# Patches loaded as halves of the partitions, and the end of the convolution layer in parts of 16 patches

**Profile.** One profiled execution on the slowest core, in us unless ns is written; L12 is line 12 of the kernel. 1 busy time (PEld: TensorE's weight loads), 2 busy tenths in 40 slices (PEclk: granted clock), 3 DMA queues, 4 the chain that ended last, 5 costly groups with the idle time before them and its releaser, 6 DMA issues. The chain is left out here.

```text
span 2489.9 us, 65559 instructions; the slowest of 8 cores (2464.4 to 2489.9 us)
## 1 busy us (share of the span) xinstructions
PE 2044.1 (82%) x27084; PEld 1428.1 (57%) x27084; DVE 1827.2 (73%) x3784; ACT 1423.3 (57%) x1993; POOL 617.0 (25%) x1555
## 2 busy tenths in 40 slices
PE   2899999999999999567575889888899988875766
PEld 2899999999999855367362332333332332265644
DVE  3777777777777347564756799999999998765555
ACT  3777777777777322154332576776777776535423
POOL 3777777777777200010000000000000000000000
PEclk9999999999999999788687899999999999987778
DMA  9999888888888412550314000103131305762142
GB/s 277 260 257 251 260 262 258 255 253 251 256 258 265 164 68 102 169 190 29 115 64 155 1 21 13 68 5 135 38 104 45 106 30 196 243 197 103 40 139 102
DMA packets 148984, 373.77 MB, mean 150 GB/s; under 512 B 14288, under 2 KB 27216, under 8 KB 144720
## 3 DMA queue, kind: packets, MB, share of 16 engines
q1 hardware_dynamic: 141776, 357.00, 46.0%
q10 hardware_dynamic: 6912, 12.59, 1.3%
HBM read 306.18 MB, written 63.36 MB: 148 GB/s over the span
## 5 line engine op out<-in xcount | busy, mean ns | idle before, releaser
L316 ACT ACTIVATE stat_y<-stat_conv_ps,stat_rstd 128x384 f32<-128x384 f32 x512 | 493.8, 970 | 211.3 <-PE stat_conv_ps L342 199.5
L342 PE MATMUL stat_conv_ps<-stat_patches,held 128*64 128x64 f32 x12288 | 495.9, 224 | 33.1 <-issue 27.3
L342 PEld LDWEIGHTS stat_conv_ps<-stat_patches,held 128*64 128x64 f32 x12288 | 473.3, 139 | 40.2 <-issue 33.9
L359 PE MATMUL stat_gram_ps<-stat_y 128*64 128x193 f32 x2048 | 420.4, 329 | 3.6 <-issue 3.2
L360 PE MATMUL stat_gram_ps<-stat_y 128*64 128x129 f32 x2048 | 371.0, 275 | 0.2
L453 DVE BATCH_NORM_STATS2 stat_raw<-stat_patches 128x6 f32<-128x192 f32 x1024 | 290.1, 346 | 29.3 <-DMA stat_patches<-patches 28.9
L295 POOL TENSOR_TENSOR stat_rstd<-stat_var,stat_half 64x4 f32<-64x4 f32 x256 | 303.9, 1187 | 18.2
L479 DVE TENSOR_SCALAR stat_patches<-stat_patches,stat_group 128x384 f32<-128x384 f32 x768 | 305.1, 454 | 0.0
L361 PE MATMUL stat_gram_ps<-stat_y 128*64 128x65 f32 x2048 | 286.5, 221 | 5.9 <-issue 5.9
L361 PEld LDWEIGHTS stat_gram_ps<-stat_y 128*64 128x64 f32 x2048 | 253.2, 137 | 7.2 <-issue 6.9
L359 PEld LDWEIGHTS stat_gram_ps<-stat_y 128*64 128x64 f32 x2048 | 240.3, 138 | 5.0 <-issue 4.5
(11 more groups left out here) (330 smaller groups left out, 4232.2 us busy)
## 6 DMA issues: line engine op xcount, KB each, us to landing
stat_patches<-patches SPq DMA_DIRECT2D x512, 384.0 KB, 4.6
held<-after SPq DMA_DIRECT2D x20, 768.0 KB, 8.3
held<-after SPq DMA_DIRECT2D x5, 3072.0 KB, 13.6
f_again<-after SPq DMA_DIRECT2D x16, 768.0 KB, 5.9
after<-wkv_h ACTq DMA_DIRECT2D x48, 256.0 KB, 2.0
wkv_h_again<-after SPq DMA_DIRECT2D x14, 768.0 KB, 7.9
held<-L_toeplitz SPq DMA_DIRECT2D x1, 6144.0 KB, 24.8
held<-x SPq DMA_DIRECT2D x3, 2048.0 KB, 17.9
```

Of the source, the lines that this page charges most:

```text
L316: act.activation(to, of, ACT.Identity, scale=deviations(s, j)).then_inc(read_act, 1)
L342: ins = pe.matmul(conv_ps[64 * image:64 * image + 64, b % BANKS, PATCHES * c:PATCHES * (c + 1)], toeplitz[:, CHUNK * (s % CHUNKS) + GROUP ...
L359: pe.matmul(bank[0:64, 0:CH + 1], here[:, 0:B3], here, start=first, stop=final, skip_group_check=True)
```

**Starting point.**

| | before |
|---|---|
| time, median of 3 | 2489.32 us (2486.09 to 2494.95) |
| the profiled execution | 2491.7 us |
| span of its slowest core | 2489.9 us (cores 2464.4 to 2489.9) |
| TensorE busy in the span | 2044.1 us (82%) |
| VectorE busy | 1827.2 us (73%) |
| ScalarE busy | 1423.3 us (57%) |
| GpSimd busy | 617.0 us (25%) |
| DMA, mean rate | 150 GB/s, 373.77 MB |

**Reference program.**

```python
def _L0_conv_ref(x, dw_w, pw_w, gamma, beta):
    ...
    h = jax.nn.relu(x)
    y = lax.conv_general_dilated(h, dw_w, window_strides=(STRIDE, STRIDE), padding=((PAD, PAD), (PAD, PAD)), rhs_dilation=(DILATION, DILATION), dimension_numbers=('NCHW', 'OIHW', 'NCHW'), feature_group_count=C_IN)
    z = jnp.einsum('nchw,oc->nohw', y, pw_w)
    mean = jnp.mean(z, axis=(0, 2, 3), keepdims=True)
    var = jnp.var(z, axis=(0, 2, 3), keepdims=True)
    zhat = (z - mean) * lax.rsqrt(var + BN_EPS)
    return zhat * gamma[None, :, None, None] + beta[None, :, None, None]
...
x = x + _L0_conv_ref(_gn(x), L0_conv_dw_w, L0_conv_pw_w, L0_conv_gamma, L0_conv_beta)
```

**Modification.** A transfer of patches now fills one half of the 128 partitions with both jobs' rows (6,144 bytes each), where it filled all partitions with one job's rows (3,072 bytes each). The layer's end works in parts of 16 patches: six groups of transposes for a part, each copied whole by ScalarE, and then three units, one for each tile of 128 output rows, of products with 512 columns. The last 64 channels of eight patches stand in partitions 0 to 63 and those of the other eight in 64 to 127, so their products take 64 rows of the array each and write different banks; the weights for them are loaded twice over. The first six groups of transposes stand ahead of the moments. The second pair of own images is done tile by tile, with each tile stored when it is ready; GpSimd adds the constant to its rows, and VectorE takes each unit's statistics right behind it.

```diff
-        patches = sb("patches", [P, BUFFERS, JOBS, IMAGES, GROUP, PATCHES])
+        patches = sb("patches", [P, BUFFERS, IMAGES, CHUNK, PATCHES])
...
+        SIXTEEN = 16
+        PARTS = PATCHES // SIXTEEN
+        TURNS = 6
+        ALL_TURNS = own * PARTS * TURNS
+        IN_TURN = (0, 2, 1)
+        UNITS = [(k, t) for k in range(PARTS) for t in IN_TURN] + [(k, t) for t in IN_TURN for k in range(PARTS, own * PARTS)]
+
+        def turned_half(k):
+
+            if k == 0:
+                return before_turned
+            q, part = divmod(k - 1, PARTS)
+            return y[:, q, SIXTEEN * part:SIXTEEN * (part + 1), :].rearrange("p n c -> p (n c)")
+
+        def turned_columns(k, kind, image):
+            return turned_half(k)[:, 1024 * kind + 512 * image:1024 * kind + 512 * image + 512]
+
+        def turn_bank(n):
+            return turn_ps if n % 2 == 0 else mix_ps
+
+        def z_bank(u, half):
+            return gram_ps[:, half, :] if u % 3 == 2 else conv_ps[:, 2 * (u % 3) + half, :]
+
+        def sublattice(k, t):
+
+            q, part = divmod(k, PARTS)
+            return own_x[q][t].rearrange("p (h a w b) -> p a b h w", a=2, w=SIDE // 2, b=2)[:, part // 2, part % 2]
...
         def arrived(eng, s):
-            eng.wait_ge(patches_in[s % BUFFERS], 16 * JOBS * (s // BUFFERS + 1))
+            eng.wait_ge(patches_in[s % BUFFERS], 16 * HALVES * (s // BUFFERS + 1))
...
-            def load_patches(s, j):
-                sp.dma_start(patches[:, s % BUFFERS, j], chunks[s // CHUNKS, s % CHUNKS][:, j]).then_inc(patches_in[s % BUFFERS], 16)
+            def load_patches(s, h):
+                rows = slice(P // HALVES * h, P // HALVES * (h + 1))
+                sp.dma_start(patches[rows, s % BUFFERS], chunks[s // CHUNKS, s % CHUNKS][rows]).then_inc(patches_in[s % BUFFERS], 16)
...
-                for j in range(JOBS):
-
-                    sp.wait_ge(conv_made, JOBS * (s - BUFFERS) + j + 1)
-                    load_patches(s, j)
+                for h in range(HALVES):
+
+                    sp.wait_ge(conv_made, JOBS * (s - BUFFERS + 1) + h)
+                    load_patches(s, h)
...
-            for q in range(own):
-                sp.wait_ge(combined, TILES * PARTS * (q + 1))
-                for t in range(TILES):
-                    sp.dma_start(out_rows[q, t], own_x[q][t]).then_inc(stored, 16)
+            sp.wait_ge(combined, 2 * TILES * PARTS)
+            for t in range(TILES):
+                sp.dma_start(out_rows[0, t], own_x[0][t]).then_inc(stored, 16)
+            for n, t in enumerate(IN_TURN):
+                sp.wait_ge(combined, 2 * (TILES + n + 1) * PARTS)
+                sp.dma_start(out_rows[1, t], own_x[1][t]).then_inc(stored, 16)
...
+            pool.wait_ge(last, 9)
+            for t in IN_TURN:
+                pool.wait_ge(own_in[1][t], 16)
+                pool.tensor_scalar(own_x[1][t], own_x[1][t], cols[:, 1, t:t + 1], None, ALU.add).then_inc(based_pool, 1)
...
+            for n in range(ALL_TURNS):
+                k, m = divmod(n, TURNS)
+                act.wait_ge(turned, n + 1)
+                to = turned_half(k)[:, 1024 * (m // 2):1024 * (m // 2 + 1)].rearrange("p (i r w) -> p i r w", i=IMAGES, r=32)
+                act.activation(to[:, :, :, 8 * (m % 2):8 * (m % 2) + 8],
+                               turn_bank(n)[:, :].rearrange("p (i r w) -> p i r w", i=IMAGES, r=32), ACT.Copy).then_inc(turned_read, 1)
...
+            def turn(n):
+
+                k, m = divmod(n, TURNS)
+                q, part = divmod(k, PARTS)
+                if n >= 2:
+                    pe.wait_ge(turned_read, n - 1)
+                kind, first = m // 2, 4 * (m % 2)
+                to = turn_bank(n)[:, :].rearrange("p (i r j b) -> p i b r j", i=IMAGES, r=32, j=4)
+                for j in range(4):
+                    at = SIXTEEN * part + first + j
+                    if kind < 2:
+                        ins = pe.transpose(to[:, :, :, :, j], y[:, q, at + 8 * kind, 0:P], ident)
+                    else:
+                        pe.transpose(to[:, :, :, :, j], y[:, q, at + 8, B3:CH], ident)
+                        ins = pe.transpose(to[0:64, :, :, :, j], y[:, q, at, 2 * B3:CH], ident)
+                ins.then_inc(turned, 1)
+
             pe.wait_ge(weights_in, 16 * len(weights))
+            pe.wait_ge(copied, DOUBLES)
+            for n in range(TURNS):
+                turn(n)
+
             pe.wait_ge(last, 1)
...
+            def pointwise(u, turns):
+
+                k, t = UNITS[u]
+                pe.wait_ge(turned_read, TURNS * (k + 1))
+                if u == 2:
+                    pe.wait_ge(tail_steps, 2)
+                if u >= 3:
+                    pe.wait_ge(combined, 2 * (u - 2))
+                if t == 1:
+                    parts_of = ((0, slice(0, 64), slice(P, CH)), (1, slice(64, 128), slice(0, B3)))
+                else:
+                    parts_of = ((t // 2, slice(0, P), slice(0, P) if t == 0 else slice(B3, CH)),)
+                for half in range(2):
+                    for image, to, cols_of in parts_of:
+                        rows = slice(64 * half, 64 * half + 64)
+                        pe.matmul(z_bank(u, half)[to], weights_cc[rows, cols_of], turned_columns(k, 2, image)[rows],
+                                  start=True, stop=False, skip_group_check=True)
+                for half in range(2):
+                    for image, to, cols_of in parts_of:
+                        ins = pe.matmul(z_bank(u, half)[to], weights_ab[:, cols_of], turned_columns(k, half, image),
+                                        start=False, stop=True, skip_group_check=True)
                 ins.then_inc(z_made, 1)
...
+                for n in turns:
+                    turn(n)
...
+                upto = min(ALL_TURNS, 8 + 3 * (u + 1))
+                pointwise(u, range(issued, upto))
+                issued = upto
...
+            def see_own(u):
+                k, t = UNITS[u]
                 q, part = divmod(k, PARTS)
...
+                dve.wait_ge(combined, 2 * (u + 1))
+                for part_of in range(2):
+                    dve.bn_stats(raw_x[:, q, t, 2 * part + part_of, :], sublattice(k, t)[:, 16 * part_of:16 * part_of + 16, :]).then_inc(own_seen, 1)
+
+            for u, (k, t) in enumerate(UNITS):
+                q = k // PARTS
+                if k == 0:
+                    dve.wait_ge(own_in[0][t], 16)
+                    dve.tensor_scalar(own_x[0][t], own_x[0][t], cols[:, 1, t:t + 1], None, ALU.add).then_inc(based, 1)
+                    dve.wait_ge(based, u + 1)
+                if k == PARTS:
+                    dve.wait_ge(based_pool, IN_TURN.index(t) + 1)
+                dve.wait_ge(z_made, u + 1)
+                for part_of in range(2):
+                    to = sublattice(k, t)[:, :, 16 * part_of:16 * part_of + 16]
+                    dve.scalar_tensor_tensor(out=to, in0=z_bank(u, part_of).rearrange("p (h w) -> p h w", w=16), scalar=cols[:, 0, t:t + 1],
+                                             in1=to, op0=ALU.mult, op1=ALU.add).then_inc(combined, 1)
...
+                if u:
+                    see_own(u - 1)
+            see_own(len(UNITS) - 1)
```

More of the change, by code:

```diff
@@ L119, in convolution_layer @@
     DOUBLES = STEPS // 2
+    HALVES = 2
     B3 = CH // 3
@@ L153, in convolution_layer @@
         raw_x = sb("raw_x", [P, own, TILES, 8, 6])
-        spare = patches[:, :, :, :, :, :].rearrange("p b j i c n -> p (b j i c n)")
+        spare = patches[:, :, :, :, :].rearrange("p b i c n -> p (b i c n)")
         y_before = y[:, 0, :, :].rearrange("p n c -> p (n c)")
         own_x = [[x[:, t, :] for t in range(TILES)],
-                 [spare[:, 0:TOKENS], y_before[:, 0:TOKENS], y_before[:, TOKENS:2 * TOKENS]]]
+                 [spare[:, 0:TOKENS], y_before[:, TOKENS:2 * TOKENS], y_before[:, 0:TOKENS]]]
         at = TOKENS
-        weights_ab, weights_bc, weights_ac, product, corner_product = (spare[:, at + n * COLS:at + (n + 1) * COLS] for n in range(5))
-        at += 5 * COLS
+        weights_ab, weights_bc, weights_ac, weights_cc, product, corner_product = (
+            spare[:, at + n * COLS:at + (n + 1) * COLS] for n in range(6))
+        at += 6 * COLS
         gram_sb, corner_sb, ident = spare[:, at:at + 129], spare[:, at + 129:at + 194], spare[:, at + 256:at + 384]
         at += 384
-        turned_ab, turned_bc = (spare[:, at + 1024 * n:at + 1024 * n + 1024].rearrange("p (k n) -> p k n", k=2) for n in range(2))
+        before_turned = spare[:, at:at + 3072]
         conv_ps = ps("conv_ps", [P, BANKS, 512])
@@ L177, in convolution_layer @@
         normalised_act, normalised_dve = sem("normalised_act"), sem("normalised_dve")
-        conv_made, read_dve, read_act, gram_made = sem("conv_made"), sem("read_dve"), sem("read_act"), sem("gram_made")
+        conv_made, based_pool, read_act, gram_made = sem("conv_made"), sem("based_pool"), sem("read_act"), sem("gram_made")
```

(61 more changed lines are left out.)

**Estimate beforehand.** The prediction took TensorE to bound both the patch stage and the layer's end. With 0 for the patch stage and about 53 us less at the end, it forecast 2436 us, range 2412 to 2468.

**Effect.** The edit cost 2.2% of the run time.

The changed kernel takes 2541.03 us (median of 4, 2539.58 to 2549.82) against 2487.98 us before: the ratio is 1.0215, with a 95% interval of 1.0184 to 1.0246. It is slower by about 53 us, clear of the noise. The profiled execution's spans run from 2528.0 to 2538.3 us, and TensorE's mean granted clock is 0.926 to 0.933, as before (0.924 to 0.930).

A forecast was written before the change was run, and what follows sets the result against it.

The forecast's parts named there:

- The patch stage: First layer's patch stage: taken as bound by TensorE, VectorE waiting 0.8 us in 700 for patches; change put at 0.
- The way to the other side: Patch loads into one half of the partitions at three quarters of 286 GB/s: 150 us more, about 2586 us; slower given 0.14.
- Seven buffers let both halves be filled at once: Patch loads: the argument against slower transfers into halves, with no size of its own.
- the sum: First layer: 0 for the patch stage plus the end's savings, less some loss to later moments; about 53 us less.
- The end of the layer: From last gram sum to next layer's first load, 181.3 us, bound by TensorE: about 53 us less, about 30 without overlap.
- the terms: Layer's end: units 107 us for 144; six turns ahead of moments; statistics and two stores leave, 21.3 us becoming about 11.
- the 24 units: Layer's end, 512-column work: 14 units of 5.3 us and ten of 3.3, 107 us in place of 144.
- in each part: Layer's end before the change: VectorE waited 2.62 us for TensorE in each of 25 parts, 4.50 us each.
- The 64-row halves overlapped: Layer's end: four shared-array products cost about 1.05 us if halves run at once; otherwise a unit costs 4.2 us.

**Why the prediction was wrong.**

The main cause of the measured outcome: each load of patches was made to end in one contiguous half of the 128 partitions, and such loads move about 228 GB/s with the DMA engines at 0.98, where loads across all partitions had moved 257 GB/s at 0.90 and had kept just ahead of TensorE. A step went from 3.10 to 3.52 us, and the patch stage grew by 109.1 us in the mean over the cores. That is why the kernel took 2541 us where 2436 was forecast. With the loads sent to even and odd partitions instead, everything else kept, 97.3 of those microseconds went and the kernel took 2450.4 us, on a chip where the kernel before took 2505. One transfer to all 128 partitions, in the same long rows, moved 246 to 255 GB/s at 0.78 to 0.81, so the length of the rows is not the cause.

- **The patch stage, forecast at no change, took 109.1 us more.** This is the step that failed. The prediction read that VectorE waited 0.8 us in 700 for patches and concluded that "rows of twice the length on half as many partitions therefore have nothing to give back". The wait shows that faster loads would gain nothing. It doesn't show how far loads may slow before they count. The margin stood beside it: 257 GB/s at a DMA share of 0.90, so at most 286, and more than a tenth less would hold TensorE up. The transfers into halves moved 228 GB/s at 0.98, at most 233, nearly a fifth less. With the changed loads alone, and the old end, the kernel took 2598.8 us in its one execution.
- **The way to the other side was named, and given 0.14.** The prediction had a transfer into half of the partitions move at three quarters of 286 GB/s, 3.66 us a step and 2586 us in all; measured were 3.52 us and 2541 us. So its mechanism was right, and its rate a little too low. The Trainium skill, "SBUF — State Buffer", in its section on the DMA port swizzle, puts the ceiling for 64 contiguous partitions at about 218 GB/s, since these partitions lie behind half of the ports. The trace agrees in kind and not in size: the cores moved 224 to 230 GB/s, somewhat above that. By the port formula of that section of the Trainium skill, alternate partitions reach all ports. The run with even and odd partitions agrees, with 249 to 261 GB/s.
- **"Seven buffers let both halves be filled at once" was the argument against it, and it fell.** A load began every 1.76 us (398 in 700 us) and took 6.3 us to land, so three or four, of both halves, were under way at a time, and the rate stayed near 228 GB/s. The Trainium skill, "SBUF — State Buffer", in its section "Can I just issue two DMAs to hit both halves?", says that two such transfers serialise. The trace agrees: with both halves under way the rate was nowhere near twice 218 GB/s.
- **A second price was not in the sum: the later release.** The changed waits ask for each load one convolution job later. In a kernel with the old form of the loads and only these later waits, the last gram sum came 12.7 to 16.5 us later (857.8 us, against 845.1 and 841.3 in two kernels with the earlier waits), and VectorE waited 27.6 us for patches. That is enough for the 14.4 us that alternate partitions left.
- **The end of the layer, forecast at 53 us less, gave 55.2.** The two are close, and the terms were about right: 97.9 us from VectorE's first combination of a product with the input to its last, where the sum had 107 for the 24 units, and 9.6 us behind the last, where it had about 11. That VectorE waited 2.62 us for TensorE "in each part" holds for the parts beside which VectorE took no statistics; in nine others it waited 0 to 0.85 us. The pace of 4.50 us a part stands even so. With the changed end alone the kernel took 2437.1 us against 2505 us on that chip, a ratio of 0.9744 (0.9657 to 0.9830). A unit, the products of one tile of rows for 16 patches, with three groups of transposes beside it, took 5.2 us (eight units from 1000.0 to 1041.8 us) where 5.3 was forecast; one without them took 2.9 us (eight units from 1048.6 to 1072.0 us) where 3.3 was forecast. The 64-row halves overlapped, as the forecast had it: two 64-row products of 512 columns took 1.06 us together, where two full ones took 1.9.
- **A loss in the end that I had not priced was free.** GpSimd's addition held one of VectorE's for 10.47 us instead of 2.35. With GpSimd made to wait, VectorE's took 2.34 us, and the end still took 124.6 us, against 124.1 without the wait.

The chances of 0.82 for faster rested on the end, which was right; they took the loads' own risk, twice the size of that gain, for a small one.

**What to carry to other kernels.**

A wait of nearly nothing tells what the present rate costs, and not what margin it has: where a change touches the loads, set the share of the DMA engines and the rate that the stage needs beside any slower rate that the new form could have. Split a load so that each part still spans all partitions, or takes alternate ones; contiguous halves cost 11% of the rate here (228 GB/s against 257). And when a buffer is asked for again later, count it where the DMA engines are already at 0.9: half a step, with seven buffers, cost 13 to 17 us here.

**What the runs showed of the hardware.**

- Transfers of 64 rows of 6,144 bytes moved 224 to 230 GB/s into the lower and upper halves of the partitions by turns, with the DMA engines at 0.97 to 0.99, and 249 to 261 GB/s at 0.81 to 0.88 into even and odd ones. On the slowest cores they landed in 6.3 and 4.8 us.
- Rows of 6,144 bytes cost no more than rows of 3,072: transfers to all 128 partitions moved 246 to 255 GB/s at 0.78 to 0.81 with the long rows, and 253 to 267 GB/s at 0.84 to 0.90 with the short ones. Over the whole execution the long rows made 116,357 packets of 148,984, for the same bytes (373.92 and 373.77 MB).
- An addition of a column to 128x4096 numbers took VectorE 2.35 us alone, or when it had begun first, and 9.0 to 10.7 us when GpSimd's own addition of the same size was under way; it then ended 2.14 to 2.16 us after GpSimd's, on every core. GpSimd's took 10.6 us alone and 12.81 us when VectorE's had begun 0.07 us before it. VectorE's combinations, with one input in the banks, took 1.41 us for two whether GpSimd ran or not. The Trainium skill, "SBUF — State Buffer", in its section on who interferes with whom, describes the first as an exclusive lock on a shared pair of ports, which VectorE's two-port modes take and whoever starts first holds for the whole instruction, and an instruction of VectorE with at most one input in SBUF, outside those modes, as free of it. The traces agree with both, with the times above.
- Cores differ: the last gram sum came between 834.7 and 853.0 us before, but only between 948.4 and 958.1 us with the slower loads, where the loads set the pace.
